# A transformer decoder on one core: two pairs of consecutive norms made as one norm each, with the outer norm's rows made later on GpSimd

**Trace summary.** One profiled execution on the slowest core, in us unless ns is written; L12 is line 12 of the kernel. 1 busy time (PEld: TensorE's weight loads), 2 busy tenths in 40 slices (PEclk: granted clock), 3 DMA queues, 4 the chain that ended last, 5 costly groups with the idle time before them and its releaser, 6 DMA issues. The chain is left out here.

```text
span 1741.9 us, 25450 instructions
## 1 busy us (share of the span) xinstructions
PE 1316.6 (76%) x9071; PEld 1001.3 (57%) x9071; DVE 1035.8 (59%) x2277; ACT 745.7 (43%) x1639; POOL 444.6 (26%) x428
## 2 busy tenths in 40 slices
PE   5999999998676995855638947658637877967885
PEld 3777777776544663732427935446524866644763
DVE  5788888886264674244665455452474828726644
ACT  4677888776042761312511221013214335535441
POOL 2898888984101002020002210010000010000000
PEclk7999999999786997976868978679878988988897
DMA  8112121210101001600004500000100002001000
GB/s 276 46 43 58 45 65 44 55 40 1 63 1 37 1 1 57 188 30 1 1 16 158 161 0 1 0 0 1 54 41 0 1 1 47 2 1 25 23 2 12
DMA packets 33403, 69.61 MB, mean 40 GB/s; under 512 B 6080, under 2 KB 17600, under 8 KB 32768
## 3 DMA queue, kind: packets, MB, share of 16 engines
q1 hardware_dynamic: 32256, 65.76, 12.4%
q0 software_dynamic: 1024, 2.23, 0.5%
HBM read 58.74 MB, written 5.18 MB: 37 GB/s over the span
## 5 line engine op out<-in xcount | busy, mean ns | idle before, releaser
L188 POOL TENSOR_TENSOR rstd<-spread,minus_half 128x4 f32<-128x4 f32 x36 | 36.8, 1023 | 955.5 <-DVE spread L170 955.5
L938 PE MATMUL l0h_scores<-l0h_k_rot,l0h_q_slots 128*128 128x128 f32 (+1 forms) x1024 | 186.6, 329 | 0.0
L938 PEld LDWEIGHTS l0h_scores<-l0h_k_rot,l0h_q_slots 128*128 128x128 f32 x1024 | 156.4, 193 | 10.8
L1025 ACT ACTIVATE l0h_scores<-l0h_scores,l0h_top 128x128 f32<-128x128 f32 (+1 forms) x256 | 100.2, 391 | 18.4 <-DVE l0h_top L1109 18.2
L1157 POOL TENSOR_TENSOR l0h_k_part<-large_weights,l0h_sines 128x512 f32<-128x512 f32 x64 | 81.2, 1268 | 28.8 <-PE l0h_scores L938 14.9
L1158 POOL TENSOR_TENSOR l0h_k_rot<-large_weights,l0h_cosines 128x512 f32<-128x512 f32 x64 | 81.1, 1267 | 0.0
L1103 DVE TENSOR_TENSOR l0h_q_slots<-l0h_q_rot,l0h_chosen 128x1024 f32<-128x1024 f32 x64 | 78.4, 1225 | 1.9 <-issue 0.3
L912 PE MATMUL l0h_projected<-XT,l0h_wq 128*128 128x256 f32 x256 | 69.0, 394 | 7.6 <-DVE l0h_q_rot L1094 5.3
L1590 ACT ACTIVATE l0n_probs<-l0n_scores,l0n_top 128x256 f32<-128x256 f32 x128 | 53.9, 484 | 39.1 <-DVE l0n_top L1621 38.9
L1109 DVE TENSOR_REDUCE l0h_top<-l0h_scores 128x2 f32<-128x256 f32 (+1 forms) x128 | 64.9, 549 | 4.5 <-PE l0h_scores L938 4.5
L1035 ACT ACTIVATE l0h_probs<-l0h_scores,l0h_share 128x128 f32<-128x128 f32 (+1 forms) x128 | 46.9, 417 | 45.8 <-DVE l0h_share L1116 45.8
(11 more groups left out here) (772 smaller groups left out, 3518.7 us busy)
## 6 DMA issues: line engine op xcount, KB each, us to landing
l1e_experts<-in_l_experts SPq DMA_DIRECT2D x16, 768.0 KB, 4.4
l0e_experts<-in_l_experts SPq DMA_DIRECT2D x15, 578.0 KB, 4.7
l0h_chosen<-l0h_chosen_dram SPq DMA_DIRECT2D x64, 128.0 KB, 2.9
large_weights<-l0a_k_dram SPq DMA_DIRECT2D x32, 128.0 KB, 3.2
small_weights<-in_w_l_ffn SPq DMA_DIRECT2D x1, 4016.0 KB, 12.0
l0h_pos<-l0h_pos_dram SPq DMA_DIRECT2D x56, 64.0 KB, 2.1
large_weights<-in_w_l_xattn SPq DMA_DIRECT2D x1, 2632.0 KB, 8.7
l3f_late<-l3f_values SPq DMA_DIRECT2D x2, 1040.0 KB, 7.0
```

What stands on the lines that cost most here:

```text
L938: mm = nc.tensor.matmul(at[:, slot], q_slots[:, s % 2, slot, part, i * P:(i + 1) * P], k_rot[:, s % 2, part, 0:KEYS[i][1]], start=False, s ...
L1025: last = nc.scalar.activation(one, one, ACT.Exp, bias=top[:, s % 2, i, slot:slot + 1], accum_out=total[:, s % 2, i, slot:slot + 1])
```

**Old kernel.**

| what | us |
|---|---|
| median of 3 runs | 1743.89 (1743.13 to 1743.99) |
| profiled execution, its own time | 1743.69 |
| its span in the trace | 1741.9 |
| PE busy, in that span | 1316.6 (76%) |
| DVE busy | 1035.8 (59%) |
| ACT busy | 745.7 (43%) |
| POOL busy | 444.6 (26%) |
| mean granted TensorE clock | 0.865 of full speed |
| attention of the feed-forward of layer 0, first to last score matmul | 547.7 to 651.6 |
| the five products of layer 1's attention, first matmul to last ScalarE read-out | 782.31 to 794.13 |

**Task.**

```python
def _layernorm(x, axis=-1, eps=1e-05):
    m = jnp.mean(x, axis=axis, keepdims=True)
    v = jnp.var(x, axis=axis, keepdims=True)
    return (x - m) / jnp.sqrt(v + eps)
...
def _L0_ffn_ref(x, ln1_g, ln1_b, Wqkv, bqkv, Wo, bo, ...):
    xn = _ln(x, ln1_g, ln1_b)          # a norm with weights, eps 1e-05
    qkv = xn @ Wqkv + bqkv
    ...
    attn = jax.nn.softmax(scores, axis=-1)
    ctx = jnp.einsum('bhqk,bkhd->bqhd', attn, v).reshape(b, s, d)
    x = x + ctx @ Wo + bo
    xn2 = _ln(x, ln2_g, ln2_b)
    ...
    return x + ff.reshape(b, s, d)

def _L1_attn_ref(x, ln_g, ln_b, mix_w, mix_b, Wi, bi, ...):
    h = (x - mu) * jax.lax.rsqrt(var + eps) * ln_g + ln_b
    ...
    return x + out
...
x = _layernorm(x + _L0_xattn_ref(x, ctx_1024, ...), axis=-1)
x = _layernorm(x + _L0_ffn_ref(x, L0_ffn_ln1_g, L0_ffn_ln1_b, ...), axis=-1)
x = _layernorm(x + _L1_attn_ref(x, L1_attn_ln_g, L1_attn_ln_b, ...), axis=-1)
```

**Modification.** The outer norm of each of the two pairs is no longer made as rows and turned on the way. One norm with the combined spread (`twice`) is made straight from the residual sum, and its transposes are multiplied and shifted on ScalarE as they leave PSUM. The outer norm's rows, which the residual needs, are made later by GpSimd (`norm_outer`), from the statistics still in `stat`: in the attention block of the feed-forward of layer 0 (there with a copy to `x_in`), and beside the five products of layer 1's attention. `g1` and `s1` become columns. The four masked copies of the keys are made by VectorE inside the `products` block, ahead of the values, and their own block goes.

```diff
@@ -155,7 +155,7 @@
 NORM_SIGNALS = "var_ready rstd_ready normed"
 
 
-def norm_vector(k, v, src, dst, signals, n, gain=None, shift=None):
+def norm_vector(k, v, src, dst, signals, n, gain=None, shift=None, twice=False):
 
 
     var_ready, rstd_ready, normed = signals
@@ -167,7 +167,11 @@
         for t in range(T)[half]:
             last = nc.vector.bn_aggr(k.stat[:, t, :], k.moments[:, t, :])
         link(v, last)
-        nc.vector.tensor_scalar(k.spread[:, half], k.stat[:, half, 1], EPS, None, ALU.add).then_inc(var_ready.sem, 1)
+        if twice:
+            ins = nc.vector.tensor_scalar(k.spread[:, half], k.stat[:, half, 1], 1.0 + EPS, EPS * EPS, ALU.mult, ALU.add)
+        else:
+            ins = nc.vector.tensor_scalar(k.spread[:, half], k.stat[:, half, 1], EPS, None, ALU.add)
+        ins.then_inc(var_ready.sem, 1)
     for i, half in enumerate(HALVES):
         v.wait_ge(rstd_ready.sem, rstd_ready.base + 2 * n + i + 1)
         for t in range(T)[half]:
@@ -187,6 +191,18 @@
         g.wait_ge(var_ready.sem, var_ready.base + 2 * n + i + 1)
         k.nc.gpsimd.tensor_tensor(k.rstd[:, half], k.spread[:, half], k.minus_half[:, half], ALU.pow)\
             .then_inc(rstd_ready.sem, 1)
+
+
+def norm_outer(k, g, copy_to=None):
+
+    nc, link, full = k.nc, k.gchain, [P, T, P]
+    link(g, nc.gpsimd.tensor_scalar(k.spread[:], k.stat[:, :, 1], EPS, None, ALU.add))
+    link(g, nc.gpsimd.tensor_tensor(k.rstd[:], k.spread[:], k.minus_half[:], ALU.pow))
+    link(g, nc.gpsimd.tensor_tensor(k.X[:], k.X[:], bc(k.stat[:, :, 0:1], full), ALU.subtract))
+    ins = nc.gpsimd.tensor_tensor(k.X[:], k.X[:], bc(k.rstd[:].unsqueeze(2), full), ALU.mult)
+    if copy_to is not None:
+        link(g, ins)
+        nc.gpsimd.tensor_copy(copy_to, k.X[:])
 
 
 def turn_normed(k, pe, signals, n, source, xt, xt_ready):
@@ -430,7 +446,8 @@
 
 
 def close_sublayer(k, tag, features, weights, chunks, bias=None, doubled=False, extra_norm=None,
-                   features_t=None, addend=None, to=None, gain=None, shift=None, norm=True):
+                   features_t=None, addend=None, to=None, gain=None, shift=None, norm=True, twice=False,
+                   on_turned=None):
 
 
 
@@ -493,7 +510,11 @@
                     nc.scalar.copy(turned_sb[:, t % 2, :], flat(t)).then_inc(turned_copied.sem, 1)
                 for i in range(2):
                     act.wait_ge(xt_ready.sem, xt_ready.base + i + 1)
-                    nc.scalar.copy(turned_to[:, i * BANK:(i + 1) * BANK], xt[:, i * BANK:(i + 1) * BANK])
+                    half = slice(i * BANK, (i + 1) * BANK)
+                    if on_turned:
+                        on_turned(turned_to[:, half], xt[:, half])
+                    else:
+                        nc.scalar.copy(turned_to[:, half], xt[:, half])
 
             @block.vector
             def _(v):
@@ -513,7 +534,7 @@
                     norm_vector(k, v, k.X[:], k.X[:], signals, 0, *extra_norm)
                     v.wait_ge(signals[-1].sem, signals[-1].base + 2)
                 if norm:
-                    norm_vector(k, v, k.X[:], normed_to, signals, norms - 1, gain, shift)
+                    norm_vector(k, v, k.X[:], normed_to, signals, norms - 1, gain, shift, twice)
 
             @block.gpsimd
             def _(g):
@@ -551,11 +572,9 @@
 
             @block.vector
             def _(v):
-                if copy_to is not None:
-                    k.vchain(v, nc.vector.tensor_copy(copy_to, src))
                 for a in addends:
                     k.vchain(v, nc.vector.tensor_tensor(src, src, a, ALU.add))
-                norm_vector(k, v, src, dst, signals, 0, gain, shift)
+                norm_vector(k, v, src, dst, signals, 0, gain, shift, twice)
 
             @block.gpsimd
             def _(g):
@@ -1377,12 +1396,14 @@
                     nc.gpsimd.tensor_copy(values[:, b, :, DX], k.own_parity)
 
         narrow_attention(k, tag + "_att", q_t, keys, values, mask, heads_out)
-        close_sublayer(k, tag + "_close", heads_out[:], [W("wo")], 1, bias=W("bo"))
-
-
-def l0_xattn(k):
+        close_sublayer(k, tag + "_close", heads_out[:], [W("wo")], 1, bias=W("bo"), **closing)
+
+
+def l0_xattn(k, xn, xn_t):
+
 
     nc = k.nc
+    W = lambda key: L0F.view(k.weights["l0_ffn"], key)
     with ExitStack() as ctx:
         keep = k.sb("l0x_keep", [P, TB, SC], F32, ctx)
         add = k.sb("l0x_add", [P, TB, SC], BF16, ctx)
@@ -1393,7 +1414,9 @@
                 k.vchain(v, nc.vector.tensor_scalar(keep[:], k.mask0[:], 0.0, None, ALU.not_equal))
                 nc.vector.tensor_scalar(add[:], keep[:], 1.0, -REPLACED, ALU.subtract, ALU.mult)
         narrow_cross_attention(k, "l0x", L0X, k.weights["l0_xattn"],
-                               lambda t: add[:, t % TB, :])
+                               lambda t: add[:, t % TB, :], to=(xn, xn_t), twice=True,
+                               on_turned=lambda out, turned: nc.scalar.activation(out, turned, ACT.Identity,
+                                                                                  bias=W("s1"), scale=W("g1")))
 
 
 def l1_xattn(k):
@@ -1406,7 +1429,7 @@
 PLACES0 = T + E0 - 1
 L0F = Pack("l0_ffn")
 for _key, _width in (("wqkv", 3 * P), ("wo", P), ("gate", E0 + 2), ("bq", 1), ("bk", 1), ("bv", P), ("bo", P),
-                     ("g1", P), ("s1", P), ("g2", P), ("s2", P), ("coef_b", 2), ("prio", E0), ("tile_no", PLACES0)):
+                     ("g1", 1), ("s1", 1), ("g2", P), ("s2", P), ("coef_b", 2), ("prio", E0), ("tile_no", PLACES0)):
     L0F.put(_key, _width)
 
 
@@ -1415,7 +1438,7 @@
     b = g("bqkv")
     return L0F.build({"wqkv": g("Wqkv"), "wo": g("Wo"), "gate": np.concatenate([g("gate_w"), g("coef_w")], axis=1),
                       "bq": column(b[:P]), "bk": column(b[P:2 * P]), "bv": on_all(b[2 * P:]), "bo": on_all(g("bo")),
-                      "g1": on_all(g("ln1_g")), "s1": on_all(g("ln1_b")), "g2": on_all(g("ln2_g")),
+                      "g1": column(g("ln1_g")), "s1": column(g("ln1_b")), "g2": on_all(g("ln2_g")),
                       "s2": on_all(g("ln2_b")), "coef_b": on_all(g("coef_b")),
                       "prio": on_all(np.arange(E0, 0, -1, dtype=np.float32)),
                       "tile_no": on_all(np.arange(PLACES0, dtype=np.float32))})
@@ -1445,8 +1468,8 @@
     with ExitStack() as ctx:
         sb = lambda name, shape, dt=F32: k.sb("l0f_" + name, shape, dt, ctx)
         x_in, xn, xn_t = sb("x_in", [P, T, P]), sb("xn", [P, T, P]), sb("xn_t", [P, N])
+        l0_xattn(k, xn[:], xn_t[:])
         dense = sb("dense", [P, 2 * F0 + F0 // P + P])
-        norm_and_turn(k, "l0f_ln1", k.X[:], xn[:], xn_t[:], W("g1"), W("s1"), copy_to=x_in[:])
         with ExitStack() as att:
             q_t, k_t = k.sb("l0f_q_t", [P, N], F32, att), k.sb("l0f_k_t", [P, N], F32, att)
             keys = k.sb("l0f_keys", [P, 4, N], F32, att)
@@ -1457,7 +1480,13 @@
             by_group = lambda x: x.rearrange("p (o g j) e -> p o g j e", o=2, g=2)
             own = lambda p: 56 if p else 24
 
+            k_taken, = k.counted("products", "taken_by_scalar")
+
             def take_values(v, out):
+                v.wait_ge(k_taken.sem, k_taken.base + 1)
+                for j in range(4):
+                    nc.vector.tensor_scalar(keys[:, j, :], k_t[:], k.own_of_four[:, j:j + 1], DX ** -0.5, ALU.mult,
+                                            ALU.mult)
                 for t in range(T):
                     for p in range(2):
                         ins = nc.vector.tensor_tensor(by_group(values[:, t])[:, :, p, :, own(p):own(p) + DX],
@@ -1480,15 +1509,8 @@
                 (VECTOR, by_tile(k, xn_t, W("wqkv")[:, 2 * P:3 * P], P), take_values),
                 (SCALAR, wide(k, W("wqkv")[:, 0:P], xn_t), activated(k, q_t[:], bias=W("bq"))),
             ], on_gpsimd=fill_values)
-            with nc.Block() as block:
-
-                @block.vector
-                def _(v):
-                    for j in range(4):
-                        nc.vector.tensor_scalar(keys[:, j, :], k_t[:], k.own_of_four[:, j:j + 1], DX ** -0.5, ALU.mult,
-                                                ALU.mult)
-
-            l0_ffn_attention(k, q_t, keys, flat, heads_t, sorted_dram, cleared, dense, dense_loaded)
+
+            l0_ffn_attention(k, q_t, keys, flat, heads_t, sorted_dram, cleared, dense, dense_loaded, x_in)
             close_sublayer(k, "l0f_mid", None, [W("wo")], 1, bias=W("bo"), features_t=[heads_t[:]],
                            to=(xn[:], xn_t[:]), gain=W("g2"), shift=W("s2"))
         share, rest, total = sb("share", [P, T]), sb("rest", [P, T]), sb("total", [P, T, P])
@@ -1496,10 +1518,9 @@
         l0_ffn_route(k, W, xn_t, share, rest, place, expert_of)
         l0_ffn_experts(k, xn, xn_t, share, rest, place, expert_of, sorted_dram, results_dram, cleared, x_in, total, dense,
                        dense_loaded)
-        norm_and_turn(k, "l0f_out", k.X[:], k.X[:], k.XT[:])
-
-
```

(22 more changed lines are left out.)

**After the run.** Run time went down by 0.98%.

| | before | after |
|---|---|---|
| median, us | 1743.94 (1743.13 to 1744.06) | 1728.59 (1727.82 to 1728.80) |
| span of the profiled execution, us | 1741.9 | 1726.0 |

The ratio of the times is 0.9902, 95% interval [0.9888, 0.9916]: 15.4 us faster.

What follows compares the result with a forecast made beforehand. No engine was taken as the limit where the change acts, but a row of stages behind barriers. 10.65 - 0.2 + 2.4 + 7.23 = 20.1 us off 1743.89 gave 1724 us, range 1719 to 1729.

Steps and rivals of the forecast that it cites:

- both steps: Layer 0's second norm stage goes, 10.65 us less 0.2 for the scaled read-out; layer 1's second norm stage goes, 7.23 us.
- the added GpSimd work: Outer norm's rows on GpSimd: 7 to 8 us beside layer 1's products, some 10 at layer 0's attention head, both hidden.
- the key copies: Layer 0's attention: VectorE starts them when ScalarE has k, at 540.03 us; keys and values end 2.4 us earlier.
- TensorE's clock: Small changes after the shift make the range 1719 to 1729 us; a clock 2% lower would add 26 us, ending at 1750.

**Why the forecast of 20 us off came out as 15.4.**

The main cause of the gain is that two whole norm stages left a row of stages that wait for each other. In the profiles the stretch from layer 0's closing sum to the next products fell from 24.11 to 13.60 us, and that from layer 1's first statistics to the convolution from 14.82 to 7.58: 10.5 and 7.2 us, together 17.7 us, where the whole span fell by 15.9. With layer 1's pair made as two stages again, the second stage of 7.22 us stood there again, and the ratio to the kernel before was 0.9936 instead of 0.9902, although layer 3's attention (below) was 3.2 us shorter in it. The forecast had 10.45 and 7.23 us for the two, read as the distance between like instructions of the two stages, barrier included; both steps held.

That the added GpSimd work is hidden held too: it took 5.9 us beside 10.8 us of products, and from the end of these products to layer 1's state it was 1.69 us with it and 1.68 us with it taken away; at the head of layer 0's attention, where it also copies the residual, it took 7.0 us, and the stretch from the first score to layer 1 kept its length (215.83 and 215.72 us). The forecast had given it 7 to 8 and some 10 us, as it reckoned 2.5 us for a wide operation of 1024 columns, where 1.90 was measured.

The step that failed is the key copies. The forecast let VectorE start them when ScalarE has k, for 2.4 us. From the first product of layer 0's attention to its first score the profiles show 1.37 us less (12.55 and 11.18), and half of that is TensorE's clock: the values product, for which VectorE waits in both kernels, ended 6.09 us after the first product before and 5.40 us after the change. From its end to the first score it took 6.46 and 5.78 us, so the move brought 0.68 us; with the copies put back alone, in a block of their own behind the values, it was 6.46 us again. The copies were written into the function that takes out the values, and the loop that calls it first waits for the values product. So in the changed kernel they start at 529.65 us, with the end of TensorE's product at 529.62, and not with ScalarE's end at 528.98. The size could be read from the old profile: VectorE's values started at 541.26, so copies and values end at 541.26 + 2.74 + 2.19 = 546.19, 1.2 us ahead of the old 547.38. With the copies put ahead of that wait, they started 0.04 us after ScalarE's k, but the first score came only 0.11 us earlier than in the changed kernel, so the 2.4 us did not come that way either.

In the same stretch the copies took 3.12 us instead of 2.74, which cost 0.4 of that 1.2 us, because GpSimd's fills of the values buffer ran beside them: with the fills a stage earlier they took 2.74, and with the copies started earlier, beside more of the fills, 3.63. The small last fill took 0.65 us where it takes 0.12 alone. The Trainium skill, page "SBUF — State Buffer", section "SBUF: two separate sides", says that VectorE in a mode of two ports and GpSimd take a shared pair of SBUF ports in turn, each for a whole instruction; these lengths agree with that, though no run shows in which mode the copies ran.

The larger part of what is missing is TensorE's clock, which the forecast had only as a width of its range and with a zero mean. Layer 3's attention, unchanged, took 40.35 us instead of 37.09 from its first product to its inner norm: its first 32 products lasted 6.76 us instead of 5.29 and its closing product 3.75 instead of 2.02, because the granted clock rose from 1.2 to 2.4 GHz 6.2 us after the first product instead of 3.1, and was at 1.2 GHz again in the closing product. It hangs on where the stage starts, and not on what it does: a pause of 2.6 us ahead of the stage brought the rise to 3.6 us and the stretch to 37.55 us. The whole times (ratio 0.9890 [0.9862, 0.9918] with the pause, 0.9902 [0.9888, 0.9916] without) lie too close to show it by themselves. Three other kernels, with layer 1's pair undone, with the key copies put back and with the key copies ahead of their wait, rose at 3.1 to 3.3 us and took 37.1 to 37.3 us. The Trainium skill, page "TensorE: Matmul & The Clock Gate", section "What's actually happening", says that the clock is set by a free-running activity monitor, so that one kernel sees more or fewer slow matmuls by its phase; the runs agree in that the same products met the rise 3.1 or 6.2 us after the first of them, and here that was worth 3.3 us.

Sum: 17.7 us of stages, 0.7 of keys and 0.7 of an earlier clock in the values product came, 0.4 lie ahead of the change, and 3.3 us of clock in layer 3, with 0.4 us of small differences elsewhere, went back: 15.9 us of span. The measured 1728.59 us lie 0.4 us inside the upper end of the forecast's range (1729), and luck had a part in that: the 0.7 us of clock and the 0.4 us ahead of the change are no work of the change. What made the stage start at the worse place stays open. The last VectorE operation of layer 2 and the first of the next block lie 0.69 us apart in the changed kernel and 0.32 before; no run took that difference alone away, and in one kernel the gap was 0.62 us and the rise still early.

**What to carry to other kernels.**

Where stages stand in a row behind barriers, the worth of a whole stage is the distance between the same instruction of that stage and of the next, and here it came one for one. Before work is moved into a helper, read what the helper waits for ahead of the call: the moved work starts with the last wait, not with its own operand. After a change that shifts later stages, look for products whose length changed though their code didn't: here 3.3 us lost in one stage and 0.7 us won in another belonged to the clock's place, and a part-by-part test must be read by stretches, not by totals.

**What the runs showed of the hardware.**

The same 510 us of code ahead of the change ended between 510.62 and 512.60 us in seven profiles, so differences of 2 us between two single executions say nothing; the unchanged stretch from layer 1's state to the end of layer 2 took 450.8 to 457.1 us in the same profiles. GpSimd's wide operations with a broadcast operand took 1.90 us for 1024 columns, less than twice the 1.27 us of a product of 512 columns in the kernel before, while its power took 1.67 us for 8 columns and 1.01 us for 4. 2.6 us of idle work added to VectorE's chain came back as 2.8 us in the stage behind it, which then stood where the clock rose earlier.
